# Reading chunk outputs along a diagonal: whole-bank transposes in place of masked adds, in a decoder layer on 8 cores

### What is the reference?

```python
xx = jnp.concatenate([x[:, 1:2, :], x[:, :-1, :]], axis=1) - x
xr, xk, xv, xg = x + xx * tm_r, x + xx * tm_k, x + xx * tm_v, x + xx * tm_g
r, k, v, g = xr @ Wr.T, xk @ Wk.T, xv @ Wv.T, sigmoid(xg @ Wg.T)
w = exp(-exp(time_decay))

def step(S, inp):
    r_t, k_t, v_t = inp
    kv = k_t[..., :, None] * v_t[..., None, :]
    o = jnp.einsum('bhi,bhij->bhj', r_t, S + u[None, :, :, None] * kv)
    S = w[None, :, :, None] * S + kv
    return (S, o)

y = o * g @ Wo.T
x = x + layernorm(y) * ln_w + ln_b
```

### What does the change do?

The masks, `first_chunk`, `add_chunk`, `to_channels` and the tile `oi` go. `turn` transposes a whole PSUM bank (128 x 512) in blocks of 32 x 32 into `turned`, ordered so that the wanted chunk of each block lies on a diagonal; `join` reads it there with one strided view. The copies of the decay tables move from DVE to ACT. `loraB` and `baseb` are loaded late, into space in the weights of v and k. The calls of all engines and the loads get a new order.

```diff
+TURN = N + L
-        oi, oiT = sb("oi", [P, N]), sb("oiT", [P, N])
+        turned = sb("turned", [P, Q * TURN])
+        by_turn = turned[:, 0:Q * N].rearrange("p (q c g j) -> p c q g j", q=Q, c=KT, g=GT)
+        picked = turned[:, :].rearrange("p (q x) -> p q x", x=TURN)[:, :, 0:N].rearrange(
+            "p q (m s) -> p m q s", s=D)[:, :, :, 0:L]
...
-            def first_chunk(n, c):
-                act.wait_ge(in_full, KT * n + c + 1)
-
-                after(act, oiT_ready, KT * (n - 1) + c + 1)
-                fn(tile(oi[:, c * P:(c + 1) * P], D), st4[c % BANKS][:, :, :, 0], ACT.Copy,
-                   scale=con["chunk"][:, 0:1]).then_inc(oi0_ready, 1)
...
-                stt(o, st4[c % BANKS][:, :, :, q], con["chunk"][:, q:q + 1], o, ALU.mult,
-                    ALU.add).then_inc(oi_ready[c % BANKS], 1)
...
-                dve.transpose(oiT[:, w], oi[:, w]).then_inc(oiT_ready, 1)
+            def turn(n, c):
+
+                dve.wait_ge(in_full, KT * n + c + 1)
                 after(dve, osum_ready, n)
+                dve.transpose(by_turn[:, c], st4[c % BANKS].rearrange("p g j q -> p q g j")).then_inc(turn_ready, 1)
 
             def join(n):
-                o = flat(oT[:, n % 2])
+                o = flat(oT[:, n % 2]).rearrange("p (m q s) -> p m q s", q=Q, s=L)
                 dve.wait_ge(added, ADDS * (n + 1))
-                dve.wait_ge(oiT_ready, KT * (n + 1))
-                tt(o, o, oiT[:], ALU.add).then_inc(osum_ready, 1)
+                dve.wait_ge(turn_ready, KT * (n + 1))
+                tt(o, o, picked, ALU.add).then_inc(osum_ready, 1)
...
+            def scan_tables():
+                act.wait_ge(tab_act, 10)
+                for c in range(KT):
+                    rows = wscan[:, c, :].rearrange("p (j n) -> p j n", n=NX)
+                    act.copy(rows[:, :, 1:NX], wpow[:, c, L:L + 1].unsqueeze(2).broadcast_to(
+                        [P, D, NX - 1])).then_inc(scan_tab, 1)
...
+                act.copy(xdecay[:, :, 1:P + 1], ew[:, :].unsqueeze(2).broadcast_to([P, KT, P])).then_inc(xdecay_tab, 1)
```

In `read_states` and `chunk_states` PE now waits for `turn_ready` where it waited for `oi_ready`. The loads on the queue of SP, in their new order:

```diff
             load_x(0)
             load_x(1)
+            load_lnw()
+            load_constants()
+            load_x(2)
+            load_weight("r")
             load_params()
-            load_constants()
-            load_weight("r")
-            load_x(2)
+            load_weight("k")
+            load_lnb()
             load_positions()
-            load_weight("k")
+            load_ctx(PREFIX)
+            load_x(3)
             load_weight("v")
-            load_x(3)
-            load_lnb()
+            load_weight("g")
+            load_wo()
             load_lora()
-            load_weight("g")
-            load_lnw()
+            load_ctx(MAIN)
+            load_base()
             load_ffn_bias()
-            load_base()
-            load_wo()
-            load_ctx(PREFIX)
-            load_ctx(MAIN)
+            load_up()
```

DVE's order of tile 3, for which 12 calls of `add_chunk` and 4 of `to_channels` go, as an example of the new order of calls:

```diff
+            scan_states(3, 2)
+            times_v(3, 3)
+            times_v(3, 4)
+            turn(3, 0)
+            scan_states(3, 3)
+            turn(3, 1)
+            gate(2)
+            turn(3, 2)
+            turn(3, 3)
             prefix_sums(1)
```

More of the change, by code:

```diff
@@ L192, in decoder_layer @@
         base_ld, out_st = sem("base_ld"), sem("out_st")
-        warm_ready, zeroed, tab_pool, tab_dve, tab_act = (sem(n) for n in (
-            "warm_ready", "zeroed", "tab_pool", "tab_dve", "tab_act"))
+        warm_ready, zeroed, tab_pool, tab_dve, tab_act, scan_tab, xdecay_tab = (sem(n) for n in (
+            "warm_ready", "zeroed", "tab_pool", "tab_dve", "tab_act", "scan_tab", "xdecay_tab"))
         bn_done = [sem(f"bn_done{k}") for k in range(4)]
@@ L213, in decoder_layer @@
                              "vexp_ready", "first_ready"))
[L214 to L217, removed]
+        ds_full, sd_ready, in_full, turn_ready, s_ready, osum_ready, og_ready = (
+            sem(n) for n in ("ds_full", "sd_ready", "in_full", "turn_ready", "s_ready", "osum_ready", "og_ready"))
         y_full, cen_ready, x1_ready, kn_ready, knT_full, kp_ready, ol_ready, dc_ready = (sem(n) for n in (
@@ L459, in _ @@
             inverse_root(0, 1)
+            add_ln_bias(0)
             position_tables()
-            decayed_queries(0)
-            decayed_keys(0)
             product(0, 0)
             product(0, 1)
-            add_ln_bias(0)
+            inverse_root(0, 2)
+            product(0, 2)
+            decayed_keys(0)
             add_ln_bias(1)
-            product(0, 2)
-            inverse_root(0, 2)
+            add_ln_bias(2)
+            product(0, 3)
+            inverse_root(0, 3)
+            product(0, 4)
@@ L483, in _ @@
+            add(1, 1)
             add_ln_bias(3)
-            add(0, 4)
-            product(1, 3)
             product(1, 4)
-            add(1, 1)
+            product(2, 0)
+            decayed_keys(2)
+            product(2, 1)
             add(1, 2)
+            product(2, 2)
+            product(2, 3)
+            decayed_queries(2)
             add(1, 3)
[L490 to L493, removed]
             inverse_root(1, 0)
@@ L495, in _ @@
             add(1, 4)
-            decayed_keys(3)
[L497 to L501, removed]
+            product(2, 4)
+            decayed_queries(3)
+            inverse_root(2, 0)
+            add(2, 1)
+            inverse_root(1, 1)
+            decayed_keys(3)
+            product(3, 0)
             later_terms(0)
-            add(2, 1)
+            product(3, 1)
+            product(3, 2)
@@ L504, in _ @@
             add(2, 2)
-            product(3, 0)
-            product(3, 1)
-            inverse_root(1, 1)
+            inverse_root(2, 1)
             add(2, 3)
-            product(3, 2)
             add(2, 4)
+            position_table(2)
+            product(3, 3)
+            product(3, 4)
             add(3, 1)
[L512 to L517, removed]
             add(3, 2)
@@ L520, in _ @@
             add(3, 4)
+            later_terms(1)
+            position_table(3)
             inverse_root(1, 2)
@@ L719, in _ @@
             scale_k(0, 2)
+            evacuate("v", 0, 0)
+            scale_k(0, 3)
+            evacuate("v", 0, 1)
+            scale_k(0, 4)
             keys(0)
-            evacuate("v", 0, 0)
-            evacuate("v", 0, 1)
-            scale_k(0, 3)
             values(0)
@@ L761, in _ @@
-            queries(2)
+            fetch_states(1, 3)
             scale_k(2, 3)
             scale_k(2, 4)
+            keys(2)
             evacuate("v", 1, 0)
+            queries(2)
             evacuate("v", 1, 1)
-            keys(2)
+            scale_k(3, 0)
+            values(2)
             later_exp(0)
-            values(2)
-            scale_k(3, 0)
-            scale_k(3, 1)
             fetch_states(2, 0)
             fetch_states(2, 1)
-            scale_k(3, 2)
+            scale_k(3, 1)
@@ L774, in _ @@
             fetch_states(2, 2)
             fetch_states(2, 3)
+            scale_k(3, 2)
             scale_k(3, 3)
+            values(3)
             keys(3)
+            fetch_states(3, 0)
+            fetch_states(3, 1)
             scale_k(3, 4)
[L779 to L787, removed]
@@ L788, in _ @@
[L788 removed]
             fetch_states(3, 2)
             fetch_states(3, 3)
[L791 to L792 removed]
+            queries(3)
+            later_exp(1)
+            evacuate("g", 1, 0)
             evacuate("g", 1, 1)
[L794 to L795 removed]
             normalise(2, 2)
+            own_logs(2)
             later_exp(2)
[L798 removed]
+            normalise(2, 3)
             own_exp(2)
[L800 removed]
@@ L872, in chunk_states @@
                 if c < BANKS:
-                    after(pe, oi_ready[c], chunk_adds(n, c))
+                    after(pe, turn_ready, KT * (n - 1) + c + BANKS + 1 if n else 0)
                 else:
@@ L968, in ffn_lora @@
             def ffn_lora(n):
-                pe.wait_ge(lora_ld, 32)
+                pe.wait_ge(up_ld, 16)
                 pe.wait_ge(midT_ready, main(n) + 1)
-                pe.matmul(pj[n % 2][:], midT[:, n % 2, :], b_sb[:], start=False, stop=True).then_inc(out_full, 1)
+                pe.matmul(pj[n % 2][:], midT[:, n % 2, :], b_sb, start=False, stop=True).then_inc(out_full, 1)
             warm_up(10)
@@ L1009, in _ @@
             project("r", 1, 1, 1)
+            read_states(0, 0)
+            read_states(0, 1)
+            project("k", 1, 0, 0)
+            head_sums(1, 0)
+            head_sums(1, 1)
             read_states(0, 2)
             read_states(0, 3)
-            head_sums(0, 4)
-            head_sums(1, 0)
-            project("k", 1, 0, 0)
             project("k", 1, 0, 1)
-            head_sums(1, 1)
+            project("k", 1, 1, 0)
             head_sums(1, 2)
+            project("k", 1, 1, 1)
             chunk_states(1, 0)
             chunk_states(1, 1)
+            head_sums(1, 3)
             chunk_states(1, 2)
-            project("k", 1, 1, 0)
```

(112 more changed lines are left out.)

238 lines of the change are left out of this document (71 added, 167 removed).

### What did one profiled run look like?

The page is one execution under the profiler, slowest core; times in us unless marked ns, Lnnn a source line. Parts: engine busy times, 40 slices in busy tenths (PEclk is TensorE's granted clock), DMA queues, the critical chain, the costliest instruction groups (busy, mean ns, idle before and its releaser), DMA issues. The chain is left out here.

```text
span 177.7 us, 2644 instructions; the slowest of 8 cores (173.4 to 177.7 us)
## 1 busy us (share of the span) xinstructions
PE 159.4 (90%) x792; PEld 122.6 (69%) x792; DVE 135.6 (76%) x286; ACT 105.0 (59%) x252; POOL 108.5 (61%) x114
## 2 busy tenths in 40 slices
PE   7659999999999999999988978999999876959992
PEld 7548888779888777894953575787873445847550
DVE  1695562862689975979699789999999999996161
ACT  0600557999759898906899999979330145140400
POOL 8208615989618998267989799986051369180700
PEclk9987999999999999999999999999999999997999
DMA  5999892000000193000000000003000000000011
GB/s 138 234 312 304 176 345 99 2 2 0 0 4 0 63 393 140 0 0 0 2 0 2 0 4 0 0 0 118 4 0 0 2 0 2 4 0 0 2 59 59
DMA packets 3614, 10.97 MB, mean 62 GB/s; under 512 B 656, under 2 KB 1296, under 8 KB 2832
## 3 DMA queue, kind: packets, MB, share of 16 engines
q1 hardware_dynamic: 3600, 10.80, 19.5%
HBM read 10.28 MB, written 0.52 MB: 61 GB/s over the span
## 5 line engine op out<-in xcount | busy, mean ns | idle before, releaser
L432 POOL TENSOR_TENSOR oT<-oT,muls 128x448 f32<-128x448 f32 (+6 forms) x28 | 23.9, 853 | 15.0 <-DVE muls L1226 13.4
L423 POOL TENSOR_TENSOR prod<-rT,kd 128x512 f32<-128x512 f32 (+6 forms) x28 | 25.4, 920 | 6.0 <-ACT kd L612 4.5
L612 ACT ACTIVATE kd<-kT,wpow 128x16 f32<-128x16 f32 (+5 forms) x96 | 24.1, 331 | 2.4 <-POOL prod L423 2.3
L1235 DVE TENSOR_TENSOR_SCAN states<-wscan,states 128x544 f32<-128x544 f32 x16 | 22.6, 1434 | 3.5 <-ACT states L649 3.5
L1179 DVE SCALAR_TENSOR_TENSOR mix_sb<-xx,par,xnT 128x256 f32<-128x256 f32 x32 | 19.0, 659 | 1.9 <-POOL xx L385 0.9
L866 PE MATMUL hs<-prod,cc 128*128 128x512 f32 (+1 forms) x40 | 18.5, 555 | 1.8 <-DVE muls L1226 1.6
L893 PEld LDWEIGHTS st<-states,bdr 128*128 128x128 f32 x128 | 16.7, 190 | 4.0 <-issue 3.9
L351 POOL TENSOR_TENSOR rstd<-var,mhalf 128x1 f32<-128x1 f32 x14 | 8.9, 633 | 17.2 <-DVE var L1151 17.0
L893 PE MATMUL st<-states,bdr 128*128 128x128 f32 x128 | 17.9, 291 | 0.8 <-DVE oi L1244 0.6
L879 PEld LDWEIGHTS st<-vexp,bdk 128*128 128x128 f32 x128 | 15.5, 191 | 4.4 <-issue 3.0
L854 PE MATMUL pj<-mix_sb,w_r 128*128 128x256 f32 x64 | 15.9, 412 | 1.9 <-DMA w_r<-wrT 1.9
(11 more groups left out here) (132 smaller groups left out, 295.2 us busy)
## 6 DMA issues: line engine op xcount, KB each, us to landing
x_sb<-x SPq DMA_DIRECT2D x4, 256.0 KB, 6.5
w_r<-wrT SPq DMA_DIRECT2D x1, 1024.0 KB, 9.4
w_k<-wkT SPq DMA_DIRECT2D x1, 1024.0 KB, 12.3
w_v<-wvT SPq DMA_DIRECT2D x1, 1024.0 KB, 14.8
w_g<-wgT SPq DMA_DIRECT2D x1, 1024.0 KB, 20.2
w_r<-baseT SPq DMA_DIRECT2D x1, 1024.0 KB, 6.7
w_o<-woT SPq DMA_DIRECT2D x1, 1024.0 KB, 8.8
vctx<-ctxT SPq DMA_DIRECT2D x2, 512.0 KB, 6.5
```

The costliest lines, as they stand in the source:

```text
L423: ins = tt(tile(prod[:, k % RING, a:z], L - d), chunks(rT[:, at(n)])[:, :, d:L], src, ALU.mult)
L432: tt(o[:, :, d:L], o[:, :, d:L], tile(muls[:, mul_ring(n, j) % RING, a:z], L - d), ALU.add).then_inc(added, 1)
L612: ins = fn(tile(kd[:, k % 2, a + c * w:a + c * w + w], L - d), tile(kT[:, at(n), c, :], L)[:, :, 0:L - d], ACT.Copy, scale=by)
L1235: dve.tensor_tensor_scan(rows, wscan[:, c, :], rows, 0.0, ALU.mult, ALU.add).then_inc(s_ready, 1)
```

### How long did it take before?

| | before |
|---|---|
| time, median of 3 (lowest to highest) | 177.76 us (177.26 to 195.99) |
| the profiled execution's own time | 179.49 us |
| span of the profiled core (core 3) | 177.7 us |
| spans of the 8 cores | 173.4 to 177.7 us |
| PE busy | 159.4 us (90%) |
| PE weight loads busy | 122.6 us (69%) |
| DVE busy | 135.6 us (76%) |
| POOL busy | 108.5 us (61%) |
| ACT busy | 105.0 us (59%) |
| HBM read, written | 10.28 MB, 0.52 MB |

### What happened to the run time?

The edit cost 1.1% of the run time.

The changed kernel takes 180.26 us (median of 4 runs, 179.32 to 180.77), the kernel before 177.51 us in the same comparison. The ratio of the two is 1.0107, with a 95% interval of 1.0057 to 1.0156; it is estimated over the single executions and is not the quotient of the two medians, which is 1.0155. So the kernel is slower, by 1% or a little more. The profiled execution took 180.16 us; its page is that of core 6, with a span of 178.2 us (all cores: 175.8 to 178.2 us, where before had 173.4 to 177.7 us).

What follows compares the result with a forecast made beforehand. The prediction took PE and DVE as both nearly full from 80 us to the attention's end, with PE's 4.25 us of idle time capping the gain. Sum: 177.8 - 3.5 + 1.0 = 175.3 us, range 171.5 to 178.8 us.

Steps and rivals of the forecast that it cites:

- The price of a transpose: Selection in the attention: 697 ns for each 128x512 transpose, so 11.2 us for 16, an estimate.
- The strongest way to the other side: Strided transposes out of PSUM take about 1.2 us, PE waits in each tile, w_r comes later: about 180 us; no separate chance.
- two decay tables: Early on DVE: moving the scan tables was claimed to take another 1.7 us from it.
- The gain in the attention: From 80 us to the attention's end near 135 us: a lighter DVE was expected to save 3.5 us.
- PE's 4.25 us of idle time: PE's idle time in the 60 us from 80 us on, claimed to cap what a lighter DVE can give.
- the DVE time that the selection frees: In the attention: 7.8 us off DVE, 1.95 us for each tile; the three later tiles free 5.9 us.
- The start: Head of the load queue: lnw and a third tile of x go before w_r, a loss of 1 us.
- The tail: After 140 us: nearly the same chain, moving by less than half a microsecond.

### Why was the prediction wrong?

The prediction was 175.3 us (171.5 to 178.8), a gain from a lighter DVE with a small loss at the start; measured was 180.26 us against 177.51 us, a ratio of 1.0107.

**The main cause.** The new order of the load queue puts the constants behind lnw and the parameters behind w_r, and the first projection starts 3.4 us later (14.44 us instead of 11.04 us on core 4, a core within 0.2 us of the median one, called the median core below). Nothing behind it absorbs this. With the head of the load queue put back and nothing else changed, the kernel took 178.27 us, level with the kernel before (ratio 1.0022, 0.9985 to 1.006) and 2.0 us less than the changed kernel; on the median core it took 3.1 us less; the new load order alone, put into the kernel before, made it 183.14 us (ratio 1.0283). The second cost, 3.5 us, lies between the last transpose of the attention and the first reciprocal of the second recurrence. Together they outweigh the 4.2 us that the attention gains. Against the prediction, which had 1 us and under half a microsecond for the two, they are 2.4 and some 3 us too much.

**The price of a transpose** was right: 697 ns were taken from one of the same shape between SBUF tiles, 700 ns were measured out of PSUM with a strided output. The strongest way to the other side, 1.2 us each, did not happen; the slower time came from elsewhere. Of the two decay tables that move to ScalarE the prediction counted one; the other had taken DVE 3.0 us on the median core. What the move of the tables gives was not tried by itself.

**The gain in the attention** had nearly the right size, in part by luck: 3.5 us were expected, capped by PE's 4.25 us of idle time, and the stretch from the first projection to the last selection fell from 120.36 to 116.13 us, by 4.2 us. But PE's idle time was not where most of it lay. From the first projection to PE's last read of the states, a stretch that fell from 118.7 to 115.2 us on the median core, PE's idle time fell from 4.6 to 3.2 us and its busy time from 114.1 to 112.0 us, for 585 and 584 matmuls; what shortened the busy time is open, as the ends of matmuls are modelled. The other 0.7 us came behind PE's last read, where the selection ends 0.9 us later instead of 1.65 us.

The reason was also only half right. The prediction laid it to the DVE time that the selection frees. The whole-bank transposes in the old order of calls left the stretch at 120.3 us: the selection cost DVE 10.5 us instead of 19.0 us, but other DVE operations grew by about what was freed, at least some of them because they now ran under GpSimd's, and PE's idle time rose from 4.6 to 5.9 us. The new order with the old selection took 128.0 us on that core, with some of the loss owed to where ScalarE's calls were put and to PE's clock. In these runs the gain came only with both parts together.

**The start** was the mis-sized term: 1 us was taken for lnw and a tile of x ahead of w_r. The bytes ahead of w_r do cost about that, 1.2 us on this core and 1.4 us by the medians of the eight (the first projection starts at 11.32 us with the old head of the queue and at 12.55 us with lnw and the tile of x behind the constants and parameters but ahead of w_r). But the step looked only at who waits for w_r. What waits first is PE's transpose of the normalised tokens, for the identity among the constants, and DVE's mixing, for the parameters; these cost another 1.9 us there, 1.6 us by the medians. In the changed kernel PE waits 5.2 us for the constants on the profiled core.

**The tail** was the step that failed outright: "nearly the same chain", under half a microsecond. From the last selection to the end it went from 43.3 to 46.0 us on the median core. The last join stands behind prefix sums that wait for GpSimd's last adds (2.3 us from transpose to join instead of 0.1 us), and ScalarE makes the key exponentials after the logarithms, so the scan starts 1.0 us later behind the gate. The first of these lies ahead of 140 us, where the prediction had no term against the change. Putting the old order back there, with the prefix sums behind the last gate, gave only 0.7 us in that stretch (179.38 us in all): the sums' 1.6 us then lie on DVE's path, which has hardly a gap there, and join and gate take 1.33 and 1.41 us instead of 0.69 us each under GpSimd's operations. What a good place for the prefix sums gives was not measured.

On the median core the stretches add up, 174.7 + 3.4 - 4.2 + 3.5 - 0.8 = 176.6 us; the last term, behind the first reciprocal, is within what cores of one kernel differ by. The time rose by more, 2.75 us between the two medians, since it goes by the slowest core.

### What carries over to other kernels?

In a reordered load queue, ask for each load who waits for it first, not which is largest: the 143 KB of constants and 16 KB of parameters, put late, cost as much as the 512 KB put ahead of w_r (1.6 to 1.9 us and 1.2 to 1.4 us). Where two engines are both nearly full, removing work from one gives time only if the order of the calls lets the other use it, so measure the lighter operation and the new order each alone. Read the whole diff of the order down to the last call: a reduction moved ahead of a join, behind another engine's long queue, cost 2.2 us, half of the gain. And look at more than one core: with the old selection in the new order the attention took 128.0 us on one core and 131.4 us or more on five of eight.

### What was not expected of the hardware?

DVE operations with two inputs in SBUF stretch under GpSimd's: with the old order put back behind the attention, a join and a gate of 0.69 us became 1.33 and 1.41 us, each ending 0.55 us behind the GpSimd operation that it met. In the kernel with the transposes alone the mixes ranged from 399 to 1572 ns and the joins from 661 to 1489 ns. Reading PSUM is not the only thing that spares an operation this: there the transposes out of PSUM kept 667 to 716 ns, those from SBUF to SBUF, with one input, 670 to 712 ns, and the products of a PSUM bank with an SBUF tile 667 to 692 ns. The masked adds of the kernel before, which read PSUM and one SBUF tile, kept 304 to 352 ns. So taking such work off DVE can free less time than it removes, if the operations with two SBUF inputs then meet GpSimd's.

A wait directly ahead of the projections can cost PE its clock, on some cores of eight. In the kernel before, core 3 waited 1.95 us for w_r, ran at a granted clock of 0.56 and 0.59 from 12 to 16 us, and took 8.86 us for 32 matmuls that took 7.17 us on core 4, which had waited 1.49 us. The length of the wait doesn't settle it: with the constants and parameters first in the changed kernel, core 0 waited 2.1 us and fell to 0.50 (1.2 GHz), while core 7 waited 3.1 us and kept 1.00. The Trainium skill, in "TensorE: Matmul & The Clock Gate", under "Part 1: The HAM clock gate (the "warmup" mystery)", describes the low level (1.2 GHz) as the default that activity releases; core 3 of the kernel before, back at 1.00 from 16 us on, inside its first projection, agrees. A wait placed ahead of work that doesn't matter, such as the warm-up matmuls, lets them take that loss: in the changed kernel these took 2.61 us on core 4 instead of 1.95 us, and the 24 matmuls behind them ran at full clock (5.42 us).
